# Relative attention: the softmax shift as two bf16 parts in 64 partitions, spread by one bf16 product per head instead of one fp32r product

### What does this kernel compute?

```python
qh, kh, vh = heads(q @ Wq.T + bq), heads(k @ Wk.T + bk), heads(v @ Wv.T + bv)
qk = einsum('bhqd,bhkd->bhqk', qh, kh)
q_rk = einsum('bhqd,qkd->bhqk', qh, r_k)        # r_k, r_v: clipped relative tables
attn = softmax((qk + q_rk) / scale, axis=-1)    # subtracts each row's maximum
out = (einsum('bhqk,bhkd->bhqd', attn, vh) + einsum('bhqk,qkd->bhqd', attn, r_v)) @ Wo.T + bo
```

### What was edited?

The shift tile gets 64 partitions in bf16 instead of 32 in fp32r. The row maxima are turned twice, into partitions 0 to 31 and 32 to 63 of the same bank, the second time by a product with the identity. VectorE writes the negated maxima rounded to bf16 into all 64 partitions, and then overwrites the upper 32 with what the rounding left. The constant of the spread has a one in both rows of a head, so that one bf16 product over 64 partitions adds the two parts. The number of spreading products is the same.

```diff
-        ident, ident_r = sb("ident", [P, P], F32), sb("ident_r", [BH, BH], F32R)
+        ident, pick_row = sb("ident", [P, P], F32), sb("pick_row", [2 * BH, BH], BF16)
...
-        row_max, shift = sb("row_max", [P, BH], F32), sb("shift", [BH, P], F32R)
+        row_max, shift = sb("row_max", [P, BH], F32), sb("shift", [2 * BH, P], BF16)
...
-            dve.tensor_copy(ident_r[:], ident[0:BH, 0:BH]).then_inc(folded, 1)
-            dve.wait_ge(folded, START + 9)
-            dve.sem_inc(folded, 1)
+            for n in range(2):
+                rows = slice(n * BH, (n + 1) * BH)
+                dve.tensor_copy(pick_row[rows, :], ident[rows, rows]).then_inc(folded, 1)
...
                     dve.wait_ge(max_turned, START + h + 2)
-                    dve.tensor_scalar(shift[:], ps_t[0][0:BH, 0:P], -1.0, None, ALU.mult).then_inc(shift_ready, 1)
+                    dve.tensor_scalar(shift[:], ps_t[0][0:2 * BH, 0:P], -1.0, None, ALU.mult).then_inc(shift_ready, 1)
+                    dve.wait_ge(shift_ready, START + 2 * h + 3)
+                    dve.scalar_tensor_tensor(shift[BH:], ps_t[0][BH:2 * BH, 0:P], -1.0, shift[BH:], ALU.mult, ALU.subtract)\
+                        .then_inc(shift_ready, 1)
...
-                            pe.wait_ge(shift_ready, START + h + 1)
+                            pe.wait_ge(shift_ready, START + 2 * h + 2)
...
                         for n in range(4):
                             ins = pe.matmul(ps_t[m % 2][:, n * P:(n + 1) * P],
-                                            ident_r[:, 4 * m + n:4 * m + n + 1].to_broadcast([BH, P]),
+                                            pick_row[:, 4 * m + n:4 * m + n + 1].to_broadcast([2 * BH, P]),
                                             shift[:], start=True, stop=True)
...
-                    pe.transpose(ps_t[0][0:BH, 0:P], row_max[:], ident[:]).then_inc(max_turned, 1)
+                    pe.transpose(ps_t[0][0:BH, 0:P], row_max[:], ident[:])
+                    pe.matmul(ps_t[0][BH:2 * BH, 0:P], row_max[:], ident[:], start=True, stop=True, tile_position=(0, BH))\
+                        .then_inc(max_turned, 1)
```

### What did one profiled run look like?

One profiled execution on the slowest core, in us unless ns is written; L12 is line 12 of the kernel. 1 busy time (PEld: TensorE's weight loads), 2 busy tenths in 40 slices (PEclk: granted clock), 3 DMA queues, 4 the chain that ended last, 5 costly groups with the idle time before them and its releaser, 6 DMA issues. The chain is left out here.

```text
span 2853.6 us, 62464 instructions
## 1 busy us (share of the span) xinstructions
PE 2079.6 (73%) x25348; PEld 1616.3 (57%) x25348; DVE 1270.3 (45%) x2402; ACT 839.7 (29%) x1484; POOL 560.0 (20%) x523
## 2 busy tenths in 40 slices
PE   4777777773775497979797988887847766766663
PEld 3454445543664376767676767676735544544442
DVE  3444444445773254545454545454516662111112
ACT  2333333321222132423232424242314551111110
POOL 1111111110001010101010101010010005888881
PEclk8888988986887577978787878787867778888895
DMA  4445454431223212222222222222011214556556
GB/s 98 84 84 91 92 96 92 87 64 58 66 67 121 55 50 39 68 46 59 45 61 43 61 45 61 46 61 46 15 43 49 73 51 119 123 119 131 130 114 186
DMA packets 255381, 216.84 MB, mean 76 GB/s; under 512 B 70100, under 2 KB 234430, under 8 KB 255024
## 3 DMA queue, kind: packets, MB, share of 16 engines
q1 hardware_dynamic: 221008, 178.48, 27.0%
q0 software_dynamic: 24576, 27.05, 5.6%
q10 hardware_dynamic: 9568, 7.87, 0.9%
HBM read 147.08 MB, written 72.45 MB: 77 GB/s over the span
## 5 line engine op out<-in xcount | busy, mean ns | idle before, releaser
L1394 PE MATMUL r_ps_s<-r_q,r_rk 96*128 96x32 bf16 x4096 | 266.1, 237 | 83.6 <-DMA r_q<-parts_scratch 67.7
L1394 PEld LDWEIGHTS r_ps_s<-r_q,r_rk 96*128 96x128 bf16 x4096 | 249.0, 123 | 102.8 <-issue 82.9
L1165 DVE TENSOR_TENSOR r_score<-r_score,r_ps_t 128x1024 f32<-128x1024 f32 x128 | 155.5, 1218 | 207.6 <-PE r_ps_t L1405 207.5
L1270 ACT ACTIVATE r_score<-r_ps_s 128x512 f32<-128x512 f32 x256 | 152.9, 597 | 252.4 <-PE r_ps_s L1394 251.8
L1186 DVE TENSOR_TENSOR r_score<-r_ps_s,r_score 128x512 f32<-128x512 f32 x256 | 162.8, 684 | 100.5 <-PE r_ps_s L1425 99.5
L1471 PE MATMUL r_ps_b<-r_score,r_rv 128*32 128x32 f32 x8192 | 181.3, 261 | 11.0 <-issue 10.4
L1471 PEld LDWEIGHTS r_ps_b<-r_score,r_rv 128*32 128x32 f32 x8192 | 153.7, 134 | 36.3 <-issue 36.1
L1947 DVE TENSOR_TENSOR e_hT<-e_sil,e_ps_gu 128x256 f32<-128x256 f32 x64 | 27.0, 421 | 324.4 <-ACT e_sil L1969 228.9
L1425 PE MATMUL r_ps_s<-r_q,r_k 96*128 96x128 bf16 x1024 | 103.9, 241 | 74.2 <-DMA r_k<-parts_scratch 48.9
L313 DVE TENSOR_REDUCE a_row_max<-a_ps_s 128x2 f32<-128x512 f32 (+1 forms) x192 | 127.4, 686 | 62.0 <-PE a_ps_s L478 56.6
L1908 POOL DMA_INDIRECT e_rows<-rows_w_scratch,k_token x128 | 135.4, 1058 | 98.8 <-DVE e_h_last L1935 60.0
(11 more groups left out here) (293 smaller groups left out, 4323.7 us busy)
## 6 DMA issues: line engine op xcount, KB each, us to landing
a_q<-parts_scratch SPq DMA_DIRECT2D x96, 128.0 KB, 4.3
a_k<-parts_scratch SPq DMA_DIRECT2D x96, 128.0 KB, 4.2
r_q<-parts_scratch SPq DMA_DIRECT2D x48, 256.0 KB, 4.1
r_k<-parts_scratch SPq DMA_DIRECT2D x48, 256.0 KB, 4.2
e_wg<-in_L_ffn_expert_wg SPq DMA_DIRECT2D x64, 128.0 KB
e_wu<-in_L_ffn_expert_wu SPq DMA_DIRECT2D x64, 128.0 KB
e_wd<-in_L_ffn_expert_wd SPq DMA_DIRECT2D x64, 128.0 KB
rows_w_scratch<-m_row SPq DMA_DIRECT2D x8, 640.0 KB, 3.2
```

The source lines that it names most:

```text
L1165: dve.tensor_tensor(part, part, bcast(ps_t[m % 2][:], NT), ALU.add).then_inc(shifted, 1)
L1270: act.activation(score[1 - t][:, c // 8, :, q0:q0 + 16], ps_s[c % 2][:].rearrange("p (h q) -> p h q", h=BH), ACT.Copy).then_inc(place_copi ...
L1394: ins = pe.matmul(ps_s[c % 2][:].rearrange("p (h q) -> p q h", h=BH)[:, n, :], rk6[:, j:j + P], q6[:, :, q], start=True, stop=True)
```

### How fast was the old version?

| | |
|---|---|
| median of 3 runs | 2859.22 us |
| profiled execution, its time / its span | 2855.38 / 2853.6 us |
| mean granted TensorE clock | 0.80 |
| busy over the span: PE, DVE, ACT, POOL | 73%, 45%, 29%, 20% |
| first and last spread (L1405) | 1000.8 and 2071.0 us |
| spreads (L1405), 512 products, busy | 124.4 us |
| relative scores (L1394), 4096 products, busy | 266.1 us |
| VectorE's addition of the shift (L1165), 128, mean | 155.5 us, 1218 ns |
| TensorE idle until q came (L1394), until k came (L1425) | 67.7, 48.9 us |

### What was predicted before the run?

TensorE was taken to bound the first halves of t=0, and k's transfer chain to end those of t=1. Gains of 22 us in seven t=0 steps and about 4 in the eighth, less 5 for small waits, gave 2838 us, range 2818 to 2857.

### What happened to the run time?

Faster: a run takes 0.73% less time than it did.

The changed kernel took 2837.08 us, the median of 12 runs (2833.15 to 2847.74), against 2858.93 us for the kernel before, run beside it (12 runs, 2847.67 to 2867.98): 21.9 us less, ratio 0.9927, 95% interval 0.9912 to 0.9942. Its profiled execution took 2833.87 us, with a span of 2832.1 us and a mean granted clock of 0.80, as before.

A forecast was written before the change was run, and what follows sets the result against it.

The forecast's parts named there:

- small waits: Between projections in the steps t=0: waits that open there take some of the 26 us gained, say 5 us.
- The size of one spread: Relative attention, first halves: four products take about 0.5 us at the low clock, 0.3 at full, giving back 0.55 or 0.3.
- The half that is lost: First halves of t=1: the eight spreads' saving, some 4.5 us a step, only lengthens the 5.77 us wait for k.
- The last step: Last step of relative attention: holds spreads alone and is bounded by VectorE's 1.22 us addition, so no gain.
- the second operation on the shift: With the second turn, some 0.6 us a step, before idle time or the chunks ahead of the first spread; costs nothing.
- the eighth step t=0: First half of the eighth step t=0: gains about 4 us, beside 22 us in the other seven.
- the sum: Steps t=0: three slow and five fast spreads give 3.2 us, 22 us in seven steps; with the eighth, 26 us.
- The strongest way to the other side: Projections of t=0: lighter TensorE stays at half clock, costing 42 us against 26 gained, 2875 us; slower given 0.06.

### Why was the prediction right, and the two terms that were off?

**The cause.** Relative attention runs in steps t=0 and t=1. The change halves the time of each spread (the four products that place four heads' shift in all partitions) on TensorE, in both kinds of step, but only the steps t=0 turn that into time; in the steps t=1 a wait for the transfers of k takes it. With the bf16 spread in the steps t=0 alone the kernel took 0.9929 of the time before, with the whole change 0.9927, and with the bf16 spread in the steps t=1 alone 1.0005. The forecast was 2838 us, 21 less than before, from 26 us gained in the steps t=0 and 5 lost to small waits; measured were 2837.08 us, 21.9 less.

**The size of one spread** was forecast at 0.3 us at the full clock and about 0.5 us at half of it, from a bf16 product of similar shape. It measured 0.32 and 0.54 us, against 0.59 and 1.04 before. The Trainium skill, "TensorE: Matmul & The Clock Gate", section "Back-to-back issue gap", gives about 81 ns a product for a stream of weight loads and products of 128 columns at the full clock; the trace agrees, with 0.32 us for four.

**The half that is lost.** The prediction said that the first halves of t=1 would end earlier only to wait longer for k, because k comes at the end of a serial chain of transfers that starts with the end of the scores one step earlier. The first halves of the seven steps went from 168.0 to 139.8 us, the waits for k from 41.8 to 69.9, and from the end of those scores to the first product with k it took 55.0 us before and 55.4 after, 55.2 with the bf16 spread in t=0 alone and 55.0 with it in t=1 alone (means of seven). With half of k's transfers left out of the kernel before and of the changed one, no wait for k stood there, and the two were 52.9 us apart instead of 21.9. With these transfers only moved to ScalarE's queue the two were 22.7 us apart: the waits for k went, but those for q grew to 78.7 and 90.6 us, so part of the limit had moved to another link of the same traffic, and more of the time from the scores of t=1 on ran at half the clock (54 us against 34).

**The last step and the second operation on the shift.** That the last step would gain nothing since VectorE's additions bound it held: from the turn of row_max to the last addition it took 10.8 us before and 10.9 after. The second turn of the row maxima and VectorE's second operation on them were forecast to cost nothing; the time ahead of the first chunk of t=0 grew by 1.7 us over eight steps.

**First term off: the eighth step t=0.** It was put at about 4 us, what eight spreads at half the clock would give; no row was named for it. Its first half gave 1.4 us (31.9 to 30.5). Five of its eight spreads ran at half the clock in both kernels, so that the spreads themselves gave 3.3 us, and 1.5 of that went to GpSimd's table add (L1062), for which TensorE waited 5.06 us instead of 3.58.

**Second term off: what happens between the savings and the end.** In a looped step t=0 the spreads gave 2.8 us, close to the 3.2 of the sum, but the first half only 2.2: 0.44 us went to a new wait for the normalised input. That is the small loss that was allowed for. Over all eight steps the spreads gave 23.8 us, counted from the start of each to the next product (50.5 to 26.7), against 26 in the sum, and the first halves 20.3. Some of that is the clock and not the spread: in the first step t=0 the first half ran 23.8 us at half the clock before and 18.3 after, and gave 5.0 us; in the fifth it was 20.3 and 13.4 us, and gave 4.4.

The prediction left out the rest of the steps t=0, from the scores to the end of the step. It became 6.9 us shorter in sum, as TensorE spent 13.7 us there at half the clock and not 22.6. This came with every kernel that had the bf16 spread in t=0: these parts took 275.1 to 280.2 us in the four traces that have it and 282.8 to 288.1 in the four that don't. Why a lighter first half lets the clock stay up later in the step stays open. The prediction also left out the stretch ahead of the first chunk of t=1, nearly all of it the wait for q, the first link of the same chain: it grew from 43.1 to 50.1 us. Of that, 4 us is time saved between the end of the scores of t=0 and the end of the step, which became waiting for q, as the transfers of q start at the end of these scores; for the rest, the transfers of q came 0.4 us a step later. The two left-out terms cancel. That they do so this exactly is luck, and so is the closeness of 21 and 21.9 us: in the one profiled execution of each kernel the relative attention differs by 17.9 us.

**The strongest way to the other side,** that a lighter TensorE stays at half the clock and the projections of t=0 double, did not occur. In the fourth step t=0 TensorE was at 0.54 of its clock for the first 15 us and at 1.0 from then on to the end of the first half, in both kernels; over the eight first halves it spent 133 us at half the clock before and 123 after.

The kernel before, by stretches of one step t=0 (us, then busy us and count of PE, PEld, DVE, ACT and POOL, granted clock, DMA share, GB/s):

```profile
1427.00:1442.00 15.00, 14.55 (x150) 13.02 (x151) 6.08 (x10) 8.05 (x14) 5.30 (x4) 0.54 0.35 88
1442.00:1463.00 21.00, 21.00 (x209) 18.79 (x207) 10.92 (x21) 14.50 (x27) 3.39 (x5) 1.00 0.17 52
```

and the kernel after:

```profile
1421.00:1436.00 15.00, 14.56 (x160) 12.44 (x159) 6.57 (x11) 8.98 (x16) 5.28 (x4) 0.54 0.34 83
1436.00:1454.50 18.50, 18.50 (x198) 16.39 (x196) 10.35 (x20) 13.30 (x26) 3.39 (x5) 1.00 0.19 58
```

The clock came back about 14 us after the start of the first chunk in both, with more work done by then in the second.

**What stays open.** Of the difference between the two profiled executions, 4.3 us lie behind the last turn of row_max, mostly in stages that the change doesn't touch, and single runs of one kernel differ by more (2833 to 2848 us for the changed one), so they are not put down to the change.

### What carries over to other kernels?

When an engine is busy nearly without a gap in a stretch, ask what ends that stretch before multiplying a saving by its count: here a chain of transfers, started one step earlier, ended half of them, and the same edit was worth 0.7% on one side and nothing on the other. Look for where such a chain starts: time saved behind its start and ahead of its end turns into waiting, and time saved ahead of its start counts. Taking a chain away by moving its transfers to another queue can lengthen a neighbour's; leaving the transfers out, as a probe, shows what the same edit would be worth without them (52.9 us here and not 21.9).

### What did the runs show of the hardware?

An fp32r product of 32 partitions by 128 columns with its weight load takes 148 ns at the full clock and 260 at half of it (0.59 and 1.04 us for four, from the start of one spread to the next product); the bf16 product over 64 partitions takes 80 and 135 (0.32 and 0.54 us for four).

The chunks of relative scores (L1394: sixteen products of 32 columns, each with a weight load of 128) take nearly the same time at either clock. Of these two rows of the kernel before, the first is at half the clock and the second at the full one:

```profile
1435.89 1.11 PE L1394 MATMUL r_ps_s<-r_q,r_rk 96*128 96x32 bf16 x16
...
1443.81 1.08 PE L1394 MATMUL r_ps_s<-r_q,r_rk 96*128 96x32 bf16 x16
```

So it costs that part next to nothing that all first halves of t=1 run at half the clock; in those halves it is the spreads that pay for it.

A wait of 2.2 us for VectorE was followed by a fall to half the clock in some steps and not in others. In the kernel before, the clock fell after it (four products of 256 columns and the scores behind them):

```profile
1756.96 0.40 PE L1425 MATMUL r_ps_s<-r_q,r_k 96*128 96x128 bf16 x4 [2.22 <-DVE r_score L1186]
...
1758.46 1.91 PE L1334 MATMUL r_ps_proj<-r_cT,r_wk_dh 128*128 128x256 f32 x4
1760.16 1.06 PE L1425 MATMUL r_ps_s<-r_q,r_k 96*128 96x128 bf16 x8
```

In the same step of the kernel after it did not:

```profile
1743.07 0.40 PE L1428 MATMUL r_ps_s<-r_q,r_k 96*128 96x128 bf16 x4 [2.22 <-DVE r_score L1186]
...
1744.56 1.13 PE L1337 MATMUL r_ps_proj<-r_cT,r_wk_dh 128*128 128x256 f32 x4
1745.53 0.61 PE L1428 MATMUL r_ps_s<-r_q,r_k 96*128 96x128 bf16 x8
```

From its first scores to its end this step took 36.9 us before and 34.6 after: 2.3 us, as much as the change saves in the first half of a looped step.
